# Expert stage: the down product of one expert behind the gate and up products of the next, with gate and up weights loaded apart

## What was changed

PE runs the down product of expert t-1 in step t, behind gate and up of t and the turned slots of t+1; the turns of the second layer's pieces move to the head of the step. The hidden rows get two buffers, the gated product is written over the silu tile, and the dequantized slice over a temporary. On DVE and ACT the work on the turned pieces moves from the end of the step to its first chunk; on DVE the split of the next gate weights moves ahead of the third chunk, the split of the up weights stays last. ACT evicts the down product and splits the down weights at the end of the step, POOL splits them behind its dequantization. SyncE loads gate and up weights apart, two experts ahead, each behind the split that frees its half of the buffer.

```diff
         act_g = [sb(f"act_g{k}", [P, CAP]) for k in range(2)]
-        h = [sb(f"h{k}", [P, CAP]) for k in range(2)]
-        hT = sb("hT", [P, 2, 3, CAP], BF16)
+        hT = [sb(f"hT{k}", [P, 2, 3, CAP], BF16) for k in range(2)]
         eo = [sb(f"eo{k}", [P, D]) for k in range(2)]
         wstage = sb("estage", [P, D])
         wr = sb("er", [P, D])
-        wm, dq = sb("em", [P, D]), sb("edq", [P, D])
...
-                def load_w(t):
-                    for n, w in enumerate((w_gate, w_up)):
-                        sp.dma_start(gu_raw[:, n, :, :],
-                                     w[bass.ds(t, 1), :, :].rearrange("a (c p) i -> p (a c) i", p=P)
-                                     ).then_inc(gu_in[n], 16)
+                def load_w(t, n):
+                    sp.dma_start(gu_raw[:, n, :, :],
+                                 (w_gate, w_up)[n][bass.ds(t, 1), :, :].rearrange("a (c p) i -> p (a c) i", p=P)
+                                 ).then_inc(gu_in[n], 16)
 
                 def load_down(t):
                     rows = w_down[bass.ds(t, 1), :, :].rearrange("a i d -> (a i) d")
@@ -1093,53 +1091,62 @@
                     for n, w in enumerate(squares):
                         sp.dma_start(square[n * 32:n * 32 + 32, :], w[bass.ds(t * 32, 32), :]
                                      ).then_inc(sq_in, 16)
-                load_w(0)
+                load_w(0, 0)
                 load_xs(0)
+                load_w(0, 1)
                 load_down(0)
                 load_mx(0)
                 load_squares(0)
+                for n in range(2):
+                    sp.wait_ge(gu_lo, n + 1)
+                    load_w(1, n)
                 sp.wait_ge(xs_ps, 2)
                 load_xs(1)
 
+                def send(t):
+                    for s in range(2):
+                        sp.wait_ge(eo_done, 2 * t + s + 1)
+                        sp.dma_start(eout_d[bass.ds(t * CAP + s * P, P), :], eo[s][:, :]).then_inc(eo_out[s], 16)
+
                 def part(t, k):
+                    if later(t, 1):
+                        sp.wait_ge(sq_ps, t)
+                        load_squares(t)
+                        sp.wait_ge(dn_lo, t)
+                        load_down(t)
+                    if not isinstance(t, int) or t < E - 2:
+                        sp.wait_ge(gu_lo, 2 * t + 3)
+                        load_w(t + 2, 0)
                     if not last_of(t, E):
-
-                        sp.wait_ge(gu_hi, 2 * t + 2)
-                        sp.wait_ge(gu_lo, 2 * t + 2)
-                        load_w(t + 1)
-                        sp.wait_ge(dn_hi, t + 1)
-                        sp.wait_ge(dn_lo, t + 1)
-                        load_down(t + 1)
-
+                        sp.wait_ge(round_done, t + 1)
+                        load_mx(t + 1)
                     if not isinstance(t, int) or t < E - 2:
                         sp.wait_ge(xs_ps, 2 * t + 4)
                         load_xs(t + 2)
+                        sp.wait_ge(gu_lo, 2 * t + 4)
+                        load_w(t + 2, 1)
                     if later(t, 1):
-                        sp.wait_ge(sq_ps, t)
-                        load_squares(t)
-                    if not last_of(t, E):
-                        sp.wait_ge(round_done, t + 1)
-                        load_mx(t + 1)
-                    for s in range(2):
-                        sp.wait_ge(eo_done, 2 * t + s + 1)
-                        sp.dma_start(eout_d[bass.ds(t * CAP + s * P, P), :], eo[s][:, :]).then_inc(eo_out[s], 16)
+                        send(t - 1)
                 repeat(sp, Steps(sp, None), E, part, unroll=2, tail=2)
+                send(E - 1)
                 for s in range(2):
                     sp.wait_ge(eo_out[s], E * 16)
 
             @block.gpsimd
             def _(pool):
-                def part(t, _):
+                def split_down(t):
                     pool.wait_ge(dn_hi, t + 1)
                     pool.tensor_tensor(dn[:, LO, 0:2, :], down_raw[:, 0:2, :], dn[:, HI, 0:2, :], ALU.subtract)
                     pool.tensor_tensor(dn[0:I - 256, LO, 2, :], down_raw[0:I - 256, 2, :],
                                        dn[0:I - 256, HI, 2, :], ALU.subtract).then_inc(dn_lo, 1)
+
+                def part(t, _):
                     pool.wait_ge(round_done, t + 1)
+                    pool.tensor_tensor(blocks(wm[:, :]), blocks(wr[:, :]), wide(wscale[:, :], MXB),
+                                       ALU.mult).then_inc(dq_done, 1)
                     if later(t, 1):
-                        pool.wait_ge(wT_ps, t)
-
-                    pool.tensor_tensor(blocks(dq[:, :]), blocks(wr[:, :]), wide(wscale[:, :], MXB),
-                                       ALU.mult).then_inc(dq_done, 1)
+                        split_down(t)
+                split_down(0)
                 repeat(pool, Steps(pool, None), E, part)
 
...
+                def send(t):
+                    for s in range(2):
+                        act.wait_ge(out_ps, 2 * t + s + 1)
+                        if later(t, 1):
+                            act.wait_ge(eo_out[s], t * 16)
+                        act.activation(eo[s][:, :], bank[4 + s][:, :], ACT.Copy).then_inc(eo_done, 1)
+
                 def part(t, k):
                     for m, (_, rows) in enumerate(IC):
                         act.wait_ge(gu_ps, 3 * t + m + 1)
                         if later(t, 1) or m >= 2:
-                            act.wait_ge(h_done, 3 * t + m - 1)
+                            act.wait_ge(hT_hi, 3 * t + m - 1)
+                            act.wait_ge(hT_lo, 3 * t + m - 1)
                         act.activation(act_g[(k + m) % 2][0:rows, :], bank[(k + m) % 2][0:rows, 0:CAP], ACT.Silu
                                        ).then_inc(silu_done, 1)
+                        if m == 0 and later(t, 1):
+                            mx_hi(t - 1)
+                            squares_hi(t - 1)
                         act.wait_ge(h_done, 3 * t + m + 1)
-                        if later(t, 1):
-                            act.wait_ge(out_ps, 2 * t)
-                        act.activation(hT[0:rows, HI, m, :], h[(k + m) % 2][0:rows, :], ACT.Copy).then_inc(hT_hi, 1)
+                        if later(t, 2):
+                            act.wait_ge(out_ps, 2 * t - 2)
+                        act.activation(hT[k][0:rows, HI, m, :], act_g[(k + m) % 2][0:rows, :], ACT.Copy
+                                       ).then_inc(hT_hi, 1)
                         if m == 1 and not last_of(t, E):
                             split(t + 1, 1 - k, 0)
                     if not last_of(t, E):
                         slots_of(t + 1, 1 - k)
                         split(t + 1, 1 - k, 1)
-                    for s in range(2):
-                        act.wait_ge(out_ps, 2 * t + s + 1)
-                        if later(t, 1):
-                            act.wait_ge(eo_out[s], t * 16)
-                        act.activation(eo[s][:, :], bank[4 + s][:, :], ACT.Copy).then_inc(eo_done, 1)
-                        if s == 0 and later(t, 1):
-                            mx_hi(t - 1)
-                            squares_hi(t - 1)
-                    if not last_of(t, E):
-                        split_down(t + 1)
+                    if later(t, 1):
+                        send(t - 1)
+                        split_down(t)
                 repeat(act, Steps(act, None), E, part, unroll=2, tail=2)
                 mx_hi(E - 1)
                 squares_hi(E - 1)
+                send(E - 1)
 
...
                     if n == 1:
+                        if later(t, 1):
+                            dve.wait_ge(wT_ps, t)
                         mx_round(dve, st, wstage[:, :], winv[:, :], wr[:, :], wm[:, :])
...
                         dve.wait_ge(silu_done, 3 * t + m + 1)
-                        if later(t, 1) or m >= 2:
-                            dve.wait_ge(hT_hi, 3 * t + m - 1)
-                            dve.wait_ge(hT_lo, 3 * t + m - 1)
-                        dve.tensor_tensor(h[(k + m) % 2][0:rows, :], act_g[(k + m) % 2][0:rows, :],
-                                          bank[(k + m) % 2][0:rows, CAP:2 * CAP], ALU.mult).then_inc(h_done, 1)
+                        gated = act_g[(k + m) % 2][0:rows, :]
+                        dve.tensor_tensor(gated, gated, bank[(k + m) % 2][0:rows, CAP:2 * CAP], ALU.mult
+                                          ).then_inc(h_done, 1)
                         mx_piece(t, k, m)
+                        if m == 0 and later(t, 1):
+                            mx_low(t - 1)
+                            squares_low(t - 1)
                         dve.wait_ge(hT_hi, 3 * t + m + 1)
-                        if later(t, 1):
-                            dve.wait_ge(out_ps, 2 * t)
-                        dve.tensor_tensor(hT[0:rows, LO, m, :], h[(k + m) % 2][0:rows, :], hT[0:rows, HI, m, :],
+                        if later(t, 2):
```

(49 more changed lines are left out.)

## The computation

```python
H, I, E, CAPACITY = 512, 352, 16, 256
buf = zeros((E, CAPACITY, H)).at[sorted_e, pos].set(x[sorted_t], mode='drop')
g = silu(einsum('ech,ehi->eci', buf, w_gate))
u = einsum('ech,ehi->eci', buf, w_up)
expert_out = einsum('eci,eih->ech', g * u, w_down)
...
def _mx_dequant(t):   # second layer, per block of 32
    scales = maximum(max(abs(blocks), -1) / 448.0, 1e-30)
    q = (blocks / scales).astype(float8_e4m3fn).astype(float32)
    return q * scales
```

## The kernel as it stood

| what | value |
|---|---|
| time, median of 3 | 2278.11 us |
| the profiled execution: its own time / its span | 2282.14 us / 2280.4 us |
| PE busy in the whole span | 1992.1 us (87%) |
| DVE / ACT / POOL busy | 1457.7 / 572.3 / 802.0 us |
| gate and up products (L1330), first and last start | 632.4 and 863.6 us |
| 700 to 860 us of the span (expert steps), in four stretches of 40 us: PE busy | 36.84, 37.04, 38.00, 37.37 us |
| the same stretches: DVE busy | 33.17, 32.65, 31.55, 32.21 us |
| the same stretches: ACT busy | 26.74, 24.70, 24.59, 26.75 us |
| the same stretches: granted clock of PE | 1.00 in all |

### Profiler output for the unedited kernel

One profiled execution on the slowest core, in us unless ns is written; L12 is line 12 of the kernel. 1 busy time (PEld: TensorE's weight loads), 2 busy tenths in 40 slices (PEclk: granted clock), 3 DMA queues, 4 the chain that ended last, 5 costly groups with the idle time before them and its releaser, 6 DMA issues. The chain is left out here.

```text
span 2280.4 us, 35910 instructions
## 1 busy us (share of the span) xinstructions
PE 1992.1 (87%) x12303; PEld 1120.2 (49%) x12303; DVE 1457.7 (64%) x2430; ACT 572.3 (25%) x1085; POOL 802.0 (35%) x632
## 2 busy tenths in 40 slices
PE   6862898899789993999988899599999999999998
PEld 1221445645467772666656666344444444444443
DVE  8967667774268884444545443377676777767774
ACT  1112122312156662323223233111111111111111
POOL 4545433343022234333334342033333333333332
PEclk9995899999999996999999999899999999999999
DMA  8737231312177774656567665223232232223322
GB/s 275 245 119 243 92 139 66 109 64 71 46 246 254 257 248 123 162 151 163 149 179 166 153 156 128 63 47 74 64 68 65 61 74 64 64 62 67 73 56 56
DMA packets 363336, 282.85 MB, mean 124 GB/s; under 512 B 249766, under 2 KB 274342, under 8 KB 363248
## 3 DMA queue, kind: packets, MB, share of 16 engines
q1 hardware_dynamic: 353104, 260.12, 41.9%
q0 software_dynamic: 10144, 21.53, 3.1%
HBM read 166.68 MB, written 62.70 MB: 101 GB/s over the span
## 5 line engine op out<-in xcount | busy, mean ns | idle before, releaser
L2124 PE MATMUL bank<-gateT,xqT 128*128 128x512 bf16 x1200 | 277.4, 381 | 37.1 <-DMA xqT<-mxb 20.4
L2124 PE MATMUL bank<-upT,xqT 128*128 128x512 bf16 x1200 | 275.4, 379 | 0.0
L2136 PE MATMUL bank<-downT,mhT 128*128 128x512 bf16 x1200 | 269.3, 382 | 6.6 <-DMA mhT<-hb 6.6
L2124 PEld LDWEIGHTS bank<-gateT,xqT 128*128 128x128 bf16 x1200 | 115.5, 98 | 186.7 <-DVE hraw L2076 26.0
L2005 POOL TENSOR_TENSOR hq<-hr,hscale 128x1024 f32<-128x1024 f32 x50 | 95.6, 1911 | 288.3 <-DVE hr L2086 288.3
L2136 PEld LDWEIGHTS bank<-downT,mhT 128*128 128x128 bf16 x1200 | 117.6, 98 | 150.4 <-DMA mhT<-hb 7.1
L2124 PEld LDWEIGHTS bank<-upT,xqT 128*128 128x128 bf16 x1200 | 117.2, 98 | 141.8
L2076 DVE TENSOR_TENSOR hraw<-mact,bank 128x512 f32<-128x512 f32 x100 | 68.4, 684 | 179.5 <-ACT mact L2039 179.5
L2035 ACT ACTIVATE hb<-hq 128x1024 bf16<-128x1024 f32 x50 | 52.8, 1057 | 439.5 <-POOL hq L2005 439.5
L1542 POOL TENSOR_TENSOR V<-arow,V 128x512 bf16<-128x512 f32 (+1 forms) x96 | 110.0, 1175 | 144.0 <-ACT V L1600 143.4
L1787 PE MATMUL bank<-xgT,wT 128*128 128x400 bf16 x768 | 140.6, 348 | 18.5 <-DVE xgT L1677 12.7
(11 more groups left out here) (255 smaller groups left out, 3507.2 us busy)
## 6 DMA issues: line engine op xcount, KB each, us to landing
crow<-in_ctx SPq DMA_DIRECT2D x32, 512.0 KB, 4.7
arow<-in_ctx SPq DMA_DIRECT2D x32, 512.0 KB, 4.1
gu_raw<-in_L_ffn_w_gate SPq DMA_DIRECT2D x16, 704.0 KB
gu_raw<-in_L_ffn_w_up SPq DMA_DIRECT2D x16, 704.0 KB, 6.2
slots_d<-zeros SPq DMA_DIRECT2D x4, 2048.0 KB
xs<-slots_d SPq DMA_DIRECT2D x16, 512.0 KB, 4.2
down_raw<-in_L_ffn_w_down SPq DMA_DIRECT2D x16, 512.0 KB, 4.5
eout_d<-eo SPq DMA_DIRECT2D x32, 256.0 KB, 2.1
```

The lines of the kernel that those rows point to most:

```text
L2124: ins = pe.matmul(bank[2 * u + v][:, :], xqT[k][:, a, c, :], w[:, h, c, i0:i0 + D], start=n == 0, stop=n == 11)
L2136: ins = pe.matmul(bank[6 + k][:, :].rearrange("p (r q) -> p r q", r=4), hT[j][:, a, c, :], downT[:, h, 2 * j + c // 4:16:4, c % 4, :], sta ...
```

## Timing with the edit

Run time went up by 2.1%.

The changed kernel took 2323.57 us (median of 4 runs, 2320.73 to 2334.4) against 2277.86 us before (4 runs): the ratio is 1.0212, 95% interval 1.0175 to 1.0249. It is slower by 45.7 us, the forecast direction, and by more than the 36 us that were forecast. Its profiled execution took 2320.73 us, with a span of 2319.0 us.

The account below looks back on a forecast made before the run. The prediction took PE's queue and a loop through DVE to bind the expert stage almost equally. Steps about +34 us, stage end +3, earlier slot load -1: +36 us, 2314 us; range 2299 to 2326 us, slower with 0.88.

Parts of the forecast that it names:

- 34 us for the steps: Expert stage: a new loop of 17.0 to 17.2 us, 2.3 to 2.5 us more a step, about 34 us over the stage.
- The loop through DVE, not PE's queue, sets the new step: Expert step: PE's queue has only some 0.2 us more than the DVE loop, which the change lengthens to 17.0 to 17.2 us.
- The low parts of the turned pieces add 1.35 us: DVE: this work leaves idle time during PE's first chunk and stands between first product and splits, adding 1.35 us a step.
- DVE's other work keeps its length: DVE in the new loop: 5.71 us to the third product as before, and 1.70 us for each of the gate and up splits.
- The gate split ahead of the third product uncovers ACT's chain: DVE's up split must wait for ACT's hidden rows, slots and high part of up, 3.03 us from the third product's start.
- PE and silu take 3.5 to 3.7 us: Behind both splits, PE's first chunk and ACT's silu take 3.5 to 3.7 us before DVE can go on.
- The end of the stage costs 3 us: End of the expert stage: the last expert's down product stands behind another one, about 3 us more.
- The earlier slot load gives back 1 us: Slot load of the expert stage: issued earlier, it gives back about 1 us.
- Weights loaded apart gain nothing: Gate and up loads: loading them apart gains nothing, since DVE and ACT hardly wait for them.
- The strongest other side: the 0.93 us a step come back: DVE's operations shrink or overlap, the loop stays under PE's queue, PE's 0.93 us wait goes: 2264 us; faster with 0.08.

## Looking back

### Why the prediction had the direction right and the size wrong

The main cause of the measured slowdown is the order of work on DVE: of the 44.8 us that the stage became longer 34.5 came from the 15 steps between experts, and 9.7 from the end of the stage. The gate and up products of an expert wait for both weight splits, DVE can't go on before PE's first chunk and ACT's silu, and this closed loop set the step already in the kernel before (14.7 us). The change put the gate split ahead of the third chunk and the low parts of two turned weight pieces behind the first; the loop grew to 16.2 us, and PE's new waits let its clock fall in more than half of the steps. With DVE's gate split alone put back behind the third chunk, the kernel took 2296.8 us instead of 2323.6. With the gate split and the work on the turned pieces both put back, and the down load issued ahead of the squares so that it isn't late, it took 2288.0 us, a ratio of 1.0031 (1.0003 to 1.0059) to before. The share of the gate split is thus shown by itself; that of DVE's low parts isn't, as with them PE's turns, ACT's high parts and two loads moved back as well.

The sum was 34 us for the steps, 3 for the end and 1 given back at the start, 36 in all; the traces have 34.5, 9.7 and 0.6 added at the start. So the step of the prediction that made its sum too small is the end of the stage, mis-sized by 6.7 us; the start adds 1.6 us. The clock, which was held constant, was wrong as well, inside the term for the steps, where another miss hid it.

Point by point:

- *The loop through DVE, not PE's queue, sets the new step.* Right: in the changed kernel PE waits 1.45 to 1.55 us for the up split in every step but the first. With the gate split and the turned pieces both put back a steady step takes 14.43 us and PE still waits 0.72 us for DVE.
- *The low parts of the turned pieces add 1.35 us.* Right in kind, too large in what came of it. From the first to the second gated product DVE took 3.32 us (739.78 to 743.10), against 2.67 before (741.49 to 744.16): 0.65 us more. The low parts took 1.21 us of it, behind 0.27 us of idle time, and the next point gave 0.79 back. Against the kernel with both put back, 2.49 us (740.27 to 742.76), it is 0.83 us; there DVE waited 0.32 us for the second silu anyway.
- *DVE's other work keeps its length.* Wrong, to the good. One tiny operation, the scales of the slice (128x16), took 0.96 us before, where POOL was splitting the down weights; in the changed kernel POOL's split had ended by then, and it took 0.17 us. With this, and a gate split that added 1.53 us and not 1.70, the way to the third product was 7.89 us, not the 8.76 of the forecast. The rows of the kernel before are:

```profile
742.54 0.96 DVE L95 TENSOR_SCALAR escale<-eamax 128x16 f32<-128x16 f32 x1
...
744.16 0.42 DVE L1267 TENSOR_TENSOR h<-act_g,bank 128x256 f32<-128x256 f32 x1
```

- *The gate split ahead of the third product uncovers ACT's chain.* Right: from the third product to the end of ACT's up part 3.03 us were forecast and 3.03 measured (747.67 to 750.70), with 1.12 us of DVE idle. The loop at full clock came to 16.1 to 16.2 us, where 17.0 to 17.2 were forecast.
- *PE and silu take 3.5 to 3.7 us.* Where the clock stayed at 1.00 they did: 3.62 us from the end of the splits to the next gated product at 773.44. But this step of the prediction failed, as it held the clock constant. In the step before that PE waited 0.77 us for POOL and, 1.1 us later, 1.53 us for DVE; the clock was 0.50 in the first 2 us of the next products, and the stretch from the end of the splits to the next gated product took 4.96 us (752.36 to 757.32). Nine of 15 steps took 17.4 to 17.9 us. Six extra matmuls in the second wait took 12.6 us off the 15 steps (255.55 to 242.96), and the kernel then took 2314.2 us instead of 2323.6. In the sum of the steps this miss and DVE's shorter work cancelled: 34 us forecast, 34.5 measured, right for a reason that was half wrong.
- *The end of the stage costs 3 us.* This is the term that was mis-sized: it cost 9.7 us (21.72 us from the last expert's first gated product to the end of the last eviction, against 11.97). Three parts make it up: the down product of expert 14 that now stands ahead of the last one, 4.0 us; a wait of 4.74 us instead of 1.67, since the down weights of expert 15 can be split only when that product has freed their one buffer; and the last down product, 6.82 us instead of 4.05, with the clock at 0.50 in its first half, behind that wait. With the last down weights in a buffer of their own the end took 18.4 us instead of 21.7: PE still waited 2.49 us, and the product took 5.73. In the kernel with DVE's order put back the end was 21.5 us, with a wait of 4.78 us, so this cost comes with the deferred down product and its one buffer, not with DVE's order.
- *The earlier slot load gives back 1 us.* Wrong: from the first load to the first gated product it took 16.68 us instead of 16.11. The up weights are now loaded third, and ACT waited 1.90 us for them where it had waited 0.57.
- *Weights loaded apart gain nothing.* Nothing speaks against it: ACT waited 0.8 us in all for these loads between 640 and 860 us before, and steady steps with loads apart, the deferred down product and the old order on DVE take 0.32 us less than before. A kernel with this part alone was not run.
- *The strongest other side: the 0.93 us a step come back.* They did not, even with the old order on DVE: a steady step fell by 0.32 us only, as the down product had been ending (752.80) just when DVE's splits did (752.47).

The Trainium skill, "TensorE: Matmul & The Clock Gate", section "A second HAM failure mode: psum-queue depth-cycling", describes a kernel in which short idles of TensorE between groups of matmuls let the clock swing between its two levels. The trace agrees in nine of the 15 steps: 0.50 behind two waits of 0.77 and 1.53 us, and 1.00 at the same place when extra matmuls filled most of the second wait.

The Trainium skill's page "SBUF — State Buffer", section "SBUF: two separate sides", says that VectorE and GpSimd share a port pair that one of them holds for a whole instruction. The trace agrees: the small DVE operation took 0.96 us beside a POOL split and 0.17 us without one. In the kernel with the turned pieces put back, where both cases occur, it took 0.17 us in nine steps and 0.21 to 1.18 us in the seven where POOL was splitting, and there it ended each time within 0.04 us of POOL's instruction.

### What to carry to other kernels

Before moving work out of an engine's wait, find the closed loop that sets the step, and count every operation inside it; an in-order engine's idle stretch may be the only free place, and what is taken out of it can lengthen the loop (here 1.35 us of work cost 0.65 to 0.83 us a step, and one moved split 26 us over the stage with the clock). A change that makes TensorE wait should be priced with the clock, from rows that show the same products at the other level. Software pipelining by one step has its price at the end of the stage: look for the single buffer that the last two steps share.

### What the runs showed of the hardware that was not expected

- TensorE's clock fell to 0.50 behind two short waits (0.77 and 1.53 us, with 1.1 us of transposes between them), but not in all steps: nine of the 15 were long. The waits were alike in both kinds of step: 0.77 and 1.45 us stood ahead of products of 9.68 us (700.76), 0.76 and 1.45 us ahead of the same products in 8.03 us (770.06). Single waits of 1.56 us, in the kernel with the gate split put back, and of 2.96 us between the end of the down product and gate and up, in the run with both operations back and the loads late, left it at 1.00, while with the turned pieces alone put back one wait of 2.42 us was followed by products of 9.70 us. So the length of the wait alone doesn't decide; what does was not settled.
- With the turned pieces alone put back, a DVE operation on 128x16 elements took up to 1.18 us instead of 0.17 when a POOL instruction was under way, and ended with it.
- 1.46 us of extra matmuls a step, six of 512 columns, made the kernel faster by 9 us by its medians (2323.57 to 2314.15).
